# Placing the seven heads of the first state bank between the turned halves of y and the rest features

**Profile.** How to read it: one execution, slowest core, us unless ns; L and a number is a source line. 1 busy time by engine, 2 the same in 40 slices (tenths; PEclk the granted TensorE clock), 3 DMA queues, 4 the chain that set the end, 5 groups by cost and what they waited for, 6 DMA issues and landing times.

```text
span 381.1 us, 13559 instructions
## 1 busy us (share of the span) xinstructions
PE 359.5 (94%) x5653; PEld 280.7 (74%) x5653; DVE 266.4 (70%) x664; ACT 265.6 (70%) x533; POOL 176.8 (46%) x272
## 2 busy tenths in 40 slices
PE   7999999999999999999999999999999999999882
PEld 3566778778777877778787777878778878878651
DVE  3535487767768776786777677787767869775884
ACT  3685767877876776787777677767767876766552
POOL 2299533463725436272554627256462725411122
PEclk9999999999999999999999999999999999999997
DMA  7910000000000000000000000000000000000000
GB/s 244 272 53 2 3 2 4 9 2 3 9 2 9 3 9 2 3 9 3 9 3 3 10 2 9 2 10 3 3 8 3 9 2 9 3 9 2 2 0 22
DMA packets 5412, 7.30 MB, mean 19 GB/s; under 512 B 668, under 2 KB 4200, under 8 KB 5352
## 3 DMA queue, kind: packets, MB, share of 16 engines
q1 hardware_dynamic: 5208, 6.35, 5.4%
q10 hardware_dynamic: 144, 0.09, 0.1%
HBM read 5.39 MB, written 1.05 MB: 17 GB/s over the span
## 4 chain that ended last, share of the span: by engine, by line
PE 44%; POOL 21%; issue 18%; ACT 8%; DVE 8%; POOLq 0%; DVEq 0%; ACTq 0%
POOL kf L1157 13%; PE ef L438 7%; PE s L399 6%; ACT prod L704 4%; PE abcd L319 3%; PE ef L376 2%; PE abcd L305 2%; PE abcd L328 2%; PE ef L373 2%; PE ef L328 2%; ACT yT L672 2%; PE abcd L330 2%; PE abcd L329 2%; POOL x_lo L1128 1%; DVE x_all L999 1%
## 5 line engine op out<-in xcount | busy, mean ns | idle before, releaser
L1157 POOL TENSOR_TENSOR kf<-k 128x1088 f32<-128x1088 f32 x30 | 66.7, 2243 | 10.0 <-ACT k L746 10.0
L373 PE MATMUL ef<-st,qf 128*64 128x66 f32 x960 | 59.1, 224 | 2.3
L376 PE MATMUL ef<-v,at 128*64 128x66 f32 x1024 | 60.3, 222 | 0.2 <-issue 0.2
L373 PEld LDWEIGHTS ef<-st,qf 128*64 128x64 f32 x960 | 51.8, 137 | 5.5 <-issue 2.8
L376 PEld LDWEIGHTS ef<-v,at 128*64 128x64 f32 x1024 | 53.8, 137 | 1.3 <-issue 1.3
L642 ACT ACTIVATE qf<-abcd,cst 128x1024 f32<-128x1024 f32 x32 | 33.9, 1111 | 21.4 <-PE abcd L291 19.0
L877 DVE SCALAR_TENSOR_TENSOR at<-abcd,cst 128x1024 f32<-128x1024 f32 x32 | 39.1, 1224 | 9.3 <-ACT abcd L655 7.7
L693 ACT ACT_TABLE_LOAD x32 | 41.1, 1283 | 1.7 <-PEq L1286 1.2
L953 DVE TENSOR_TENSOR prod<-ef,mix_all 128x512 f32<-128x512 f32 x28 | 19.4, 692 | 31.2 <-PE ef L330 31.2
L655 ACT ACTIVATE abcd<-abcd,cst 128x1024 f32<-128x1024 f32 x32 | 34.5, 1082 | 6.5 <-PE abcd L319 4.7
L399 PEld LDWEIGHTS s<-v,kf 128*64 128x64 f32 x840 | 28.1, 137 | 12.6 <-issue 10.8
(11 more groups left out here) (195 smaller groups left out, 891.1 us busy)
## 6 DMA issues: line engine op xcount, KB each, us to landing
out<-x_all SPq DMA_DIRECT2D x16, 64.0 KB, 1.5
xT_all<-xT SPq DMA_DIRECT2D x1, 960.0 KB, 8.1
w_raw<-w1T SPq DMA_DIRECT2D x1, 768.0 KB, 4.4
w_raw<-w2T SPq DMA_DIRECT2D x1, 768.0 KB, 10.7
w_raw<-wkv SPq DMA_DIRECT2D x1, 640.0 KB, 5.8
wo_sb<-wo SPq DMA_DIRECT2D x1, 512.0 KB, 9.1
wqk_sb<-wqk SPq DMA_DIRECT2D x1, 256.0 KB, 3.0
cst<-consts SPq DMA_DIRECT2D x1, 128.0 KB, 3.9
```

The lines of the kernel that those rows point to most:

```text
L373: nc.tensor.matmul(ef[half, p, c:c + VW], qf[k % 2][:, h, half], st[:, h, :], start=first, stop=False, skip_group_check=True)
L376: mm = nc.tensor.matmul(ef[half, p, c:c + VW], at[:, h, half], v1[:, h, :], start=first and not k, stop=True, skip_group_check=True)
L1157: nc.gpsimd.tensor_tensor(out4, here, ahead, ALU.mult).then_inc(kp_ready, 1)
```

**Starting point.**

- median of three runs: 383.42 us (382.97 to 384.54)
- profiled execution: time, span: 382.92 us, 381.1 us
- mean granted TensorE clock: 0.994 of full speed
- busy share TensorE matmul, weight load: 94%, 74%
- busy share VectorE, ScalarE, GpSimd: 70%, 70%, 46%
- VectorE: scaling a unit of products (L953), 512 columns: 691 ns
- VectorE: sum of the first layer's products (L971): 1753 ns
- VectorE: masking the scores of eight heads (L877): 1224 ns, twice a chunk

**Task.**

```python
qf, kf = taylor_exp(q), taylor_exp(k)          # [1, x/d^(1/4), vec(x x^T)/(sqrt(2) sqrt(d))]
A = jnp.tril(jnp.einsum('bhnf,bhmf->bhnm', qf, kf))
y = jnp.einsum('bhnm,bhme->bhne', A, v) / (row sums of A)
x = layernorm(x + y @ Wo)
h = gelu(mixture(x, C1, W1))                   # C1, C2, C3: softmax over the top 3 of 12, by token
x = layernorm(x + mixture(h, C2, W2) + C3 @ b2)
```

**Patch.** In all chunks but the first, the three heads ahead of `attend(k, 1)` and the four ahead of `scores` are put together, after `turn_y` and before the waits of `query_rest`. In chunk 0 all seven heads move from behind `query_rest` to the same place. No instruction is added or removed but the waits that go with a second piece.

```diff
                     query_features(n)
-                    if k:
-                        grow_state(k, 0, range(0, 3))
                     attend(k, 1)
                     if k == 0:
                         project_unit(4, bank[1])
...
                         nc.tensor.matmul(FB[:, 0:NR * NE], pw_sb[:], uT_sb[:], start=True, stop=True).then_inc(rw_done, 1)
+                    grow_state(k, 0)
                     pe.wait_ge(yt_ready, 2 * k + 1)
                     if k:
                         pe.wait_ge(prod1_a, c + 1)
...
                     query_rest(n)
                     if k:
                         first(c, 1)
-                    grow_state(k, 0, range(3 if k else 0, HPB))
                     scores(n)
                     project_y(k)
```

**Effect.** Change in run time: +1.2%.

The changed kernel takes 387.99 us (median; 387.91 to 388.41) against 383.51 us for the kernel before on the same chip: a ratio of 1.0116 (95% interval 1.0093 to 1.0138), slower by about 4.5 us. The profiled spans are 386.2 us and 381.1 us; the granted clock is 0.994 of full speed in both, so the upper of its two levels (2.4 GHz), and it plays no part.

The account below looks back on a forecast made before the run. The prediction took TensorE to bound the kernel, its matmuls busy for 94% of the span. About 2 us from late chunks and some 0.5 us for the scores were summed to +2.4 us, giving 385.7 us, range 383.5 to 387.5 us.

Parts of the forecast that it names:

- The wait for the turned half: Behind the turned halves on TensorE: a wait of 0.34 us, which the seven heads fill.
- the heads ahead of the second attend were free: Ahead of the second attend: taking three heads out starts it no sooner; about 0.5 us more idle time opens.
- the scores: TensorE after the third expert unit: scores start as before, near 205.1, or wait 0.1 us; 0 to +0.1 us a chunk.
- the wait that was named: Ahead of the scores: they may wait 0.1 us for ScalarE's squares of the rest features (0.69 us).
- The 0.5 us put down for the scores: The scores' share of the forecast sum: some 0.5 us.
- the late chunks: Delta matmuls behind the second mask: third expert unit 0.5 us later, 0.4 us each in about five chunks, or 2 us.
- VectorE would then work without a gap: VectorE after the third expert unit: product 0.69, sum 1.75, two masks of 1.22 us, without a gap.
- the forecast sum of +2.4 us: Whole kernel: 2 us from about five late chunks with some 0.5 us for the scores, given as +2.4 us.
- The way to the other side: TensorE: one piece saves a switch, 0.2 us a chunk in 14 chunks, late mask covered: 381.5 us; faster by over 0.5%: 0.06.

**Why the direction was right and the size wrong.**

**The cause.** TensorE bounds this kernel, and the change moved three heads of matmuls out of a wait that they had filled for nothing, into its open stream, where they cost 0.36 us a chunk. Ahead of the second attend TensorE must wait for the normalized half of y anyway: it starts 4.37 us into the chunk with the heads there and 4.38 us without them. The wait for the turned half that the seven heads were to fill, 0.25 us in a usual chunk, is already filled by four of them.

The experiments split the difference. With only the four heads moved the kernel took 382.26 us, 1.2 less than the kernel before (383.43 us beside it). With the three others moved as well, and chunk 0 left as it was, it took 387.34 us: these three heads alone are 5.1 us between the medians. The traces with four and with all seven moved show 0.35 us of it in each of chunks 2 to 14 (22.20 and 22.55, 21.95 and 22.30) and 0.21 in chunk 1, 4.8 us together. The change in chunk 0 is the rest up to 387.99 us, 0.98 us in the trace. Against the kernel before, the four heads give back 0.23 us in a usual one of chunks 1 to 9, which leaves +0.12 there, and cost 0.27 us in chunks 10 to 14, which makes +0.62.

**Right: the heads ahead of the second attend were free.** The prediction said that the attend would start no sooner and that about 0.5 us of idle time would open; 0.56 us opened in 13 chunks, and 0.16 in chunk 1.

**Nearly right: the scores.** They were forecast to start when they did before, or 0.1 us later. They start 0.11 to 0.12 us later in a usual chunk, and behind the rest features their weight loads wait up to 0.5 us for ScalarE's squares, the wait that was named. The forecast was made from a chunk in which the wait for the turned half was 0.34 us, where the usual one is 0.25, so the seven heads covered less than was assumed. The 0.5 us put down for the scores came out as +0.51 in chunks 1 to 9.

**Mis-sized: the late chunks.** The prediction had the third expert unit 0.5 us later, and 0.4 us of it reaching TensorE in about five chunks through the product, the sum and the second mask, 2 us in all. The path, the stage and the number of chunks were right; the term was 0.62 us each, 3.1 us. The step that failed is that VectorE would then work without a gap. The unit came 0.6 us later, and up to the first mask 0.2 us of that was taken up, since before, the last thing that mask had needed was ScalarE's squares (295.49 us in chunk 12) and not the sum (295.40 us): it started 0.40 us later (14.38 against 13.98 us into chunk 12). But 0.22 us opened between the two masks. The second half of the score squares stands behind the Gelu on ScalarE, and the Gelu waits for the late sum; the prediction had no such term. The delta matmuls had no slack to take any of it up: already before, they started 0.06 us behind the end of the masks. (In chunk 9 of the changed kernel a projection unit of 1.02 us stands ahead of them, and they don't wait.) With the Gelu put behind those squares the kernel took 386.23 us, and a late chunk 21.99 us instead of 22.30 (21.68 before), so that order of two instructions is half of the 0.62 us. The page PSUM — Partial Sum Buffer of the Trainium skill, section "Engine vs sequencer instructions", says that the queues of ScalarE and VectorE are strictly first in, first out; the trace agrees: in chunk 12 of the changed kernel ScalarE idled 0.47 us until the sum was there, the Gelu began at 299.24 us and the squares behind it at 299.45, though the last of their scores had been computed by 297.62 us.

**Missed: chunk 0.** The sum was made from a chunk of the steady stage, in which the third expert unit stands between the rest features and the scores. Chunk 0 has no such unit. There all seven heads were the cover for ScalarE's squares (0.69 us), and moved ahead they left TensorE idle for 0.93 us: +0.98 us, which the forecast sum of +2.4 us didn't hold. With chunk 0 alone put back, the trace shows 15.92 us for it again, as before, and the kernel took 387.34 us.

**The way to the other side** was a saving of 0.2 us a chunk by one piece of matmuls instead of two. A piece does seem to have a fixed cost: four heads took 0.61 us and seven 0.97, so by estimate a matmul costs 0.03 us (0.36 over 12) and a piece 0.13 us beyond its matmuls. But the piece that fell away stood in the wait ahead of the attend, where its fixed cost was free as well. The page TensorEngine Tiling (Array Packing) of the Trainium skill, section "Key Properties", says that a change of tiling mode drains TensorE. The trace bears that out only in part: before, there was idle time on the weight loads ahead of these 64-column pieces 29 times, 10.8 us in all, but none in chunk 8 ahead of the 28 matmuls of the other bank, which follow the 128-column product with Wo. No run here separates a drain from other causes of that time.

**What the sum should have been:** 0.98 for chunk 0, about 0.5 to 1.1 for chunks 1 to 9, and 3.1 for chunks 10 to 14, 4.6 to 5.2 us, where 2.4 was forecast. (The forecast's own terms, 2 us and 0.5 us, add up to 2.5; the 0.1 us changes nothing here.)

**What to carry to other kernels.**

Work in an engine's stream that stands in a wait is free; price a move by what the work covers at its old place and what of the wait at the new place is still uncovered, and count only the surplus, per piece. Here four heads were enough for the second wait, and the three others had a better place already. Then follow what was pushed back (here an expert unit) through the in-order queues of the other engines to the next wait of the bounding engine, look there for an instruction that waits for the late result and holds up ready work behind it (here the Gelu), and do it for each kind of pass: the first one, the ones with a projection unit ahead of the delta matmuls and the ones without gave +0.98, +0.12 and +0.62 us.

**What was not expected.**

Moving an independent producer ahead of a wait can be worth more than filling the wait with neutral work. With the third expert unit directly behind the transposes, and the seven heads between the rest features and the scores, the kernel took 381.49 us, under the kernel before (ratio 0.9949, 0.9934 to 0.9965), although the wait ahead of the second attend stayed open (0.56 us in 13 chunks). The unit covers the copy of the turned half on ScalarE, the heads cover the squares, and VectorE gets the unit about 1.6 us earlier than in the changed kernel (10.38 against 11.99 us into chunk 12), so that it waits for the score squares and no longer holds up the delta matmuls.
